# One stream of self-attention units, with the cross attention of one group fed between the units of the next

**Profiler page.** One profiled execution on the slowest core, in us unless ns is written; L12 is line 12 of the kernel. 1 busy time (PEld: TensorE's weight loads), 2 busy tenths in 40 slices (PEclk: granted clock), 3 DMA queues, 4 the chain that ended last, 5 costly groups with the idle time before them and its releaser, 6 DMA issues.

```text
span 3122.7 us, 55910 instructions
## 1 busy us (share of the span) xinstructions
PE 2862.7 (92%) x20538; PEld 2119.8 (68%) x20538; DVE 2285.1 (73%) x6971; ACT 1915.1 (61%) x5383; POOL 1234.7 (40%) x1065
## 2 busy tenths in 40 slices
PE   6778999998999998999998999998999998999897
PEld 2566776676676676676676776676776676776675
DVE  3987777786777786777786777786777696677687
ACT  3336777546777546777545777655777645777643
POOL 1534445233445243444343444342444343444431
PEclk8889999999999999999999999999999999999999
DMA  2000000000000000000000000000000000000000
GB/s 72 23 1 29 1 1 2 29 1 30 1 1 1 22 8 30 1 1 1 22 8 29 1 1 1 22 8 30 1 1 1 22 7 29 1 1 1 1 14 14
DMA packets 17855, 37.09 MB, mean 12 GB/s; under 512 B 1904, under 2 KB 8816, under 8 KB 17456
## 3 DMA queue, kind: packets, MB, share of 16 engines
q1 hardware_dynamic: 17584, 33.53, 3.2%
HBM read 32.47 MB, written 1.05 MB: 11 GB/s over the span
## 4 chain that ended last, share of the span: by engine, by line
PE 54%; DVE 29%; ACT 15%; issue 2%; POOL 0%; DMA 0%; SPq 0%; DVEq 0%; POOLq 0%
PE ps L787 10%; PE ps L769 8%; ACT work L1060 8%; PE ps L757 7%; PE ps L798 6%; PE ps L530 4%; PE ps L662 3%; PE ps L532 3%; PE ps L531 3%; DVE work L1237 3%; DVE cmx L1234 3%; PE ps L840 3%; DVE work L1387 2%; DVE big_lo L1369 2%; DVE csum L1244 2%; DVE lnbuf L1307 2%
## 5 line engine op out<-in xcount | busy, mean ns | idle before, releaser
L1572 POOL TENSOR_TENSOR work<-work,rden 128x512 f32<-128x512 f32 x768 | 782.3, 1040 | 855.4 <-DVE rden L1393 855.1
L1060 ACT ACTIVATE work<-work,nmx 128x256 f32<-128x256 f32 x1536 | 762.3, 497 | 364.2 <-DVE nmx L1387 360.8
L1387 DVE CUSTOM_DVE_ANT_0 work<-ps,maskb,rowscale 128x256 f32<-128x256 f32 x1536 | 651.0, 480 | 46.3 <-PE ps L757 46.1
L787 PE MATMUL ps<-pt,vals 128*64 128x256 f32 x3072 | 460.9, 393 | 47.9 <-ACT pt L1066 35.4
L1369 DVE TENSOR_TENSOR big_lo<-ps,big_hi 128x512 fp32r<-128x512 f32 x384 | 248.2, 687 | 246.6 <-ACT big_hi L1046 246.6
L769 PEld LDWEIGHTS ps<-ident,work 128*128 128x128 f32 x3072 | 330.5, 141 | 138.8 <-issue 100.0
L769 PE MATMUL ps<-ident,work 128*128 128x128 f32 x3072 | 418.7, 279 | 0.0
L1397 DVE COPY pt<-ps 128x512 f32<-128x512 f32 x384 | 264.2, 688 | 180.3 <-PE ps L769 180.3
L787 PEld LDWEIGHTS ps<-pt,vals 128*64 128x64 f32 x3072 | 204.3, 136 | 241.9 <-issue 87.5
L1536 POOL TENSOR_TENSOR work<-work,crec 128x1024 f32<-128x1024 f32 x112 | 213.2, 1903 | 341.7 <-DVE crec L1246 339.5
L757 PE MATMUL ps<-big_hi 64*128 64x256 f32 x1536 | 258.0, 331 | 40.5 <-DVE big_lo L1369 37.4
(11 more groups left out here) (222 smaller groups left out, 5512.4 us busy)
## 6 DMA issues: line engine op xcount, KB each, us to landing
stage<-in_wv SPq DMA_DIRECT2D x6, 512.0 KB, 7.1
wo<-in_wo SPq DMA_DIRECT2D x6, 512.0 KB, 3.9
stage<-in_cqT SPq DMA_DIRECT2D x6, 512.0 KB, 4.6
stage<-in_co SPq DMA_DIRECT2D x6, 512.0 KB, 6.0
stage<-in_w SPq DMA_DIRECT2D x12, 256.0 KB, 2.9
stage<-in_wq SPq DMA_DIRECT2D x5, 512.0 KB, 5.1
stage<-in_wk SPq DMA_DIRECT2D x5, 512.0 KB, 5.9
stage<-in_mask SPq DMA_DIRECT2D x8, 256.0 KB, 2.7
```

Source lines behind the costliest of these rows:

```text
L787: m = pe.matmul(ps[64 * h:64 * h + 64, 0:SEQ], V[:, 2 * b + kt, e], T[:, 512 * h + 256 * kt:512 * h + 256 * kt + 256], start=kt == 0, stop ...
L1060: e = act.activation(P4[:, a, h, :], P4[:, a, h, :], ACT.Exp, bias=nmx[:, x, c:c + 1], scale=-1.0, accum_out=den[:, x, c:c + 1])
L1387: k = dve.tensor_tensor_reduce(P4[:, a, h, :], ps[:, 256 * a:256 * a + 256], maskb[:, n, :], rowscale[:, n:n + 1], BIG, ALU.add, ALU.min, ...
L1572: pool.tensor_tensor(P4[:, a, :, :], P4[:, a, :, :], r, ALU.mult).then_inc(up("pool_nm", l, u, a), 1)
```

**Starting point.**

| what | before |
|---|---|
| median of 3 runs | 3128.22 us (3127.46 to 3133.24) |
| the profiled execution's own time | 3124.95 us |
| its span in the profile | 3122.7 us |
| TensorE matmul busy | 2862.7 us, 92% of the span, 20538 instructions |
| VectorE busy | 2285.1 us, 73% |
| ScalarE busy | 1915.1 us, 61% |
| GpSimd busy | 1234.7 us, 40% |
| chain that ended last, by engine | TensorE 54%, VectorE 29%, ScalarE 15% |

**Reference program.**

```python
def step(t, p):                      # six layers, H = 16 heads of D = 64
    skv, sq, sow, sob, ckv, cq, cow, cob, w1, b1, w2, b2, pg, pb = p
    tn = _ln(t, norm_g, norm_b)
    t = _mha(tn, tn, skv, sq, sow, sob, tgt_mask) + t      # 256 keys
    tn = _ln(t, norm_g, norm_b)
    t = _mha(src, tn, ckv, cq, cow, cob, src_mask) + t     # 64 keys, src = context
    tn = _ln(t, pg, pb)
    t = t + (jax.nn.relu(tn @ w1 + b1) @ w2 + b2)          # 128 -> 512 -> 128
    return (t, None)

x = _L0_xattn_ref(x, ctx_512, ctx_512, ...)   # gated cross attention, layer norm
x = _L1_xattn_ref(x, ctx_512, ...)            # cross attention, one head
x = _L2_xattn_ref(ctx_512, x, mask, ...)      # scan of step over six layers
x = _L3_xattn_ref(x, ctx_512, ...)            # softmax over tokens, layer norm
```

**Patch.** The whole run becomes one stream of 384 units (six layers of four groups of 16 units). When the units of a group are over, a background chain for this group starts: layer norm, folded keys, values, four cross tiles, layer norm, feed-forward, next layer norm. Its steps are placed between the units of the next group, one step at each of two ticks per unit. In the first block, groups 0 and 1 go ahead of the first unit, and groups 2 and 3 are fed between units of layer 0. The output projection is made unit by unit into one PSUM bank that is held for a group's 16 units, instead of at the end of a group. Folded keys are made for one group at a time (128 columns per matmul, four times as many), and the values' product serves both batches of a group (half as many). Self attention and cross attention get buffers of their own; projected queries and keys are kept for two head pairs. The weights of the next layer are split into halves and loaded inside the stream.

```diff
-        big_hi = sb("big_hi", [128, 8192], F32R)
-        big_lo = sb("big_lo", [128, 8192], F32R)
-        vals = sb("vals", [128, 8192])
...
+        qk_hi = sb("qk_hi", [128, 2, 2, GTOK], F32R)
+        qk_lo = sb("qk_lo", [128, 2, 2, GTOK], F32R)
+        V = sb("V", [128, GT, 1024])
+        oT = sb("oT", [128, 2, SEQ])
+        hT = sb("hT", [128, 4, GTOK])
+        C_hi = sb("C_hi", [128, NHP, 4, NCTX], F32R)
+        C_lo = sb("C_lo", [128, NHP, 4, NCTX], F32R)
+        Vp = sb("Vp", [128, 2, NHP, DM])
...
+        cwork = sb("cwork", [128, 1024])
+        cpt = sb("cpt", [128, 1024])
...
+    def tiles(l, g, gap):
+
+        at = dict(cs=0, ce=1, cn=2, ct=4, co=5)
+        hj = None
+        for tick in range(gap * (GT - 1) + at["co"] + 1):
+            steps = []
+            for step in ("ct", "co", "cs", "ce", "cn"):
+                i, rest = divmod(tick - at[step], gap)
+                if rest == 0 and 0 <= i < GT:
...
+                        steps.append((step, l, g, i))
+            yield steps
+        return hj
...
+    def cross(l, g, gap):
+        if l >= 0:
+            yield from beside(layer_norm(l, 1, g), [[]] + list(folded(l, g)))
+        else:
+            yield from folded(l, g)
+        yield [("vt", l, g, 0)]
+        yield [("vt", l, g, 1)]
+        hj = yield from tiles(l, g, gap)
+        if l < 0:
+            yield from first_and_second(g, hj[0])
+            return
         j = yield from layer_norm(l, 2, g)
         yield from feed_forward(l, g, j)
...
-        back.start(values_and_weights(l))
-        cross_tiles(l, True)
...
+    back.start(cross(-1, 0, 2))
+    back.start(self_mask())
+    tick(14)
+    back.start(cross(-1, 1, 2))
+    while ("ln_d", 0, 0, 0) not in {step[:4] for step in plan}:
+        tick()
...
+    total = NLAYER * NG * 16
...
+    for k in range(total + 4):
+        slot, s = k // 16, k % 16
+        l, g, u = where(k)
+        if k < total:
+            add("sc", l, u)
+        if 1 <= k <= total:
+            add("nm", *where(k - 1)[::2])
+        if k == 0:
+            back.start(cross(-1, 2, 4))
+        tick()
+        if 2 <= k < total + 2:
+            add("tu", *where(k - 2)[::2])
+        if k >= 4:
+            add("op", *where(k - 4)[::2])
+        if 3 <= k < total + 3:
+            add("va", *where(k - 3)[::2])
+        if s == 3 and slot:
+            back.start(cross(*where(k - 16)[:2], 4 if slot < NLAYER * NG else 2))
+        if k < total:
+            if k % 2 == 0 and k + 2 < total:
+                qk(k // 2 + 1)
+            if 3 <= s < 7:
+                v(slot, 1, s - 3)
+            if 11 <= s < 15 and slot + 1 < NLAYER * NG:
+                v(slot + 1, 0, s - 11)
...
+        tick()
+    plan.extend(back.drain())
...
+                for h in range(4 * c, 4 * c + 4):
+                    par, hp = h % 2, h // 2
+                    o = C_bank(ps)[:, hp % 2, 1:3, :] if par else C_bank(ps)[:, hp % 2, 0:4:3, :]
+                    if l >= 0:
+                        w = G[:, 1024 * par + 128 * hp:1024 * par + 128 * hp + 128]
+                        pe.matmul(o, w, mHH[:, s].rearrange("p (b k) -> p b k", b=2), start=True, stop=False)
+                        m = pe.matmul(o, w, mLL[:, s].rearrange("p (b k) -> p b k", b=2), start=False, stop=True)
...
+            def op(l, u):
+                g, hp, b = unit(u)
+                if u % 16 == 0:
+                    ps, before = banks.take("out", l, g, free=("dve_out", l, g), hold=True)
+                    on.wait_ge(*at(*before))
...
                 for a in range(2):
...
+                    c = 256 * b + 128 * a
+                    m = pe.matmul(ps[:, c:c + 128], o[:, 128 * a:128 * a + 128], wo[:, hp, :], start=u % 16 == 0 and a == 0,
+                                  stop=u % 16 == 15 and a == 1)
+                m.then_inc(up("pe_op", l, u), 1)
+                if u % 16 == 15:
+                    banks.release("out", l, g)
```

**Estimate beforehand.** TensorE alone was taken to bound a layer at 436 us (415 us at 95% use); 185 us start + 6 x 436 + 65 us end = 2866 us. Predicted 2865 us, 8 in 10 between 2750 and 3000.

**After the run.** The edit cost 2.1% of the run time.

| what | before | with the change |
|---|---|---|
| median | 3128.99 us (3127.46 to 3133.24, 4 runs) | 3196.55 us (3191.1 to 3202.99, 4 runs) |
| span of the profiled execution | 3122.7 us | 3201.2 us |
| TensorE's mean granted clock | 0.977 | 0.949 |
| time at half clock, worked out | 144 us | 327 us |

The change made the kernel slower: ratio 1.0214, 95% interval 1.0189 to 1.0240. In the records the granted clock is either 1.0 or 0.5 (2.4 or 1.2 GHz), so the time at half clock is twice what the mean lacks of 1, times the span: 2 x 0.051 x 3201.2 = 327 us.

The account below looks back on a forecast made before the run.

Parts of the forecast that it names:

- That TensorE alone would bound a layer: Mixed layer: TensorE's need is 277 us self attention plus an estimated 135 us cross part, resized products included 415 us.
- The two resized products: Cross attention, per layer: value products halve, about 7 us less issue; folded keys, four times as many matmuls, about 10 us more.
- That VectorE needs 350 us of a layer and so doesn't bound: Mixed layer: VectorE needs some 350 us, below TensorE's 415 us, so it doesn't set the layer's length.
- That in-order queues cost 5%: Each layer: in-order queues and eight shared PSUM banks keep TensorE at 95% use, so 415 us become 436 us.
- The clock was taken as full: Whole run: the sum has no term for a lowered clock; 0.84 is noted only before the first unit.
- The start: Before the first unit: about 185 us instead of 250, since only two groups' cross attention precedes it.
- The end: After the last unit: one group's cross attention, feed-forward and last block stand alone, about 65 us.
- The way to the other side: Stream: late VectorE and ScalarE stall each unit, a layer stays at 480 us, exposed end, 3140 us; slower given 0.05.

Follow-up runs that it names:

- run 327: No run's label: "Over the run 327 us were at half clock" gives the half-clock time of the changed kernel, whose measured median is 3196.55 us.

**Why the prediction was wrong.**

The forecast was 2865 us, from a start of 185 us, six layers of 436 us and an end of 65 us. Measured were 3196.55 us; in the trace the start took 171 us, the first layer 512 us, the others about 484 us each, and the end behind the last unit 91 us.

**The main cause.** The kernel with the change is slower because the steps that are fed between the units stand at places in TensorE's queue where their operands aren't ready. TensorE takes its steps in order, so a cross tile's transposes that wait for GpSimd, a projection that waits for a PSUM bank which VectorE hasn't emptied, and a layer norm's transposes that wait for normalized rows hold up the units behind them: 78.8 + 11.5, 73.5 and 58.5 us in the trace. With a small wait beside them (14.4 us over the run) they are 36 us of 483 in a middle layer, all the time in which TensorE has no matmul under way there. The mixing was to take such time away; over the run it grew from 260 to 332 us. With the same work and two changes of order only (a cross tile's transposes behind the next tile's score products, and the younger chain's steps ahead of the older one's) the kernel took 3066.37 us, 130 us less and 2.0% faster than the kernel before; with a refinement of the layer norms' inverse roots left out of VectorE's work as well, 3030.69 us.

**That TensorE alone would bound a layer.** This is the step that failed. The sum reached 436 us as TensorE's own need (415 us) at a use of 95%. A middle layer took 484 us; TensorE counts as busy for 446 of 482 us there, and busy doesn't mean that it was the limit. When 22 us of matmuls per layer were left out, which by this step had to give some 130 us, the time fell by 45.5 us only, and the wait for GpSimd's division grew from 78.8 to 126.9 us. The 415 us themselves are neither confirmed nor refuted. The two resized products came out 4 us a layer dearer in busy time than forecast: 17 us more for the folded keys, put at 10, and 10 us less for the values, put at 7. No run here came below about 455 us a layer, and there, with both changes of order and the refinement left out, TensorE was busy for 441 of 456 us at clock 0.99: little idle time was left, which speaks for a need above 415 us, but doesn't show it.

The Trainium skill warns of this ("Perfetto Trace Analysis", section Identifying the Most-Contended Engine): matmul busy time is no good measure of how near TensorE is to its limit, the share of weight loads is a better one. The trace is in line with it, with weight loads busy for 69% of the span where matmuls show 90%.

**That VectorE needs 350 us of a layer and so doesn't bound.** The mean was right (353 us of 483) and said nothing of the places that matter. The layer norm of one chain and the keys and values of the next fall into the same units; in one such stretch VectorE is busy for 6.50 of 6.80 us and TensorE for 2.79. With the refinement of the inverse roots left out, some 7 us less VectorE work per layer and all matmuls kept, the kernel took 3126.35 us, 70 us less. The Trainium skill ("Perfetto Trace Analysis", section Identifying the Most-Contended Engine) calls the occupancy of VectorE a fair measure of how close it is to its limit. In the trace that is so for the stretch of 7 us (96%); the mean over a layer (73%) rightly shows room and hides the burst.

**That in-order queues cost 5%.** The right mechanism, mis-sized. 5% of a layer are 21 us. In the trace the three waits and a small one beside them make 36 us of a middle layer, and to this comes the clock.

**The clock was taken as full.** It was not in the sum at all. In a stretch of 50 us that holds two of these waits (1300 to 1350 us) the granted clock is 0.93; right behind a wait of 2.5 us it is 0.72 over 4.3 us, and right behind one of 3.7 us it is 0.54 over 3.7 us, so that it fell from 2.4 to 1.2 GHz. Over the run 327 us were at half clock, against 144 us before. With one of the three waits filled with matmuls that nobody reads, 217 us were at half clock and the kernel took 3185.37 us, 11 us less although more was computed. With the refinement of the inverse roots left out instead, the same matmuls were busy for 32 us less at 108 us less of half clock. At that rate the 183 us more at half clock are worth some 55 us, an estimate. The Trainium skill tells the same of the cause ("TensorE: Matmul & The Clock Gate", Part 1): the slow state is the default, and activity is what lifts it.

**The start.** Forecast 185 us instead of 250, measured 171 us; the 250 were misread, since the first unit of the kernel before starts at 230.4 us. But two groups of the first block were only moved: the first layer that carries them takes 512 us where the kernel before took 477, so of the 59 us that the first unit starts earlier, about 35 are given back there. The sum forgot this.

**The end.** Forecast 65 us, measured 91 us. One group's chain stands alone there and its links wait for each other; TensorE is busy for 58.41 us of the 91. From the start of the last layer on, the kernel takes 582 us instead of 511. Before, the last tiles of all four groups shared that stretch. The two changes of order don't mend this: with them it is still 568 us, while a middle layer fell from 484 to 461 us.

**The way to the other side** that the forecast named, units stalling on late fed steps at 480 us a layer with an exposed end, is what happened (484 us). Its time of 3140 us (3130 by the sum's own start and end) lacked the first layer's burden and the longer end. A slower kernel was given a chance of 5%.

So the outcome in the profiled executions is made of: 59 us won at the start, 66 us lost in the first five layers, 72 us lost in the last layer and the end. No run took the end apart; its share is read from the traces alone.

**What to carry to other kernels.**

When two stages with different limits are to be mixed, don't divide the work of an engine by the length of a layer: look, in stretches of a few microseconds, at what each engine has just ahead of every fed step, because here an in-order queue paid for the worst places (36 us of a layer) and not for the mean. Place a fed step where its operand has been ready for a while, and put one with ready operands (here the next tile's score products) ahead of one that waits; two such changes of order were worth 130 us of 3197 here. Count what is only moved, to the first layer and to the end, and look at the granted clock behind every wait of TensorE.

**What the runs showed of the hardware.**

Tiny VectorE instructions were not always tiny. The last two of the Newton step work on 128x4 elements, and over the run one of them took from 169 to 1758 ns:

```profile
L1332 DVE TENSOR_SCALAR ve<-ve x80: 169/897/1758, 112.8 to 3195.4; 128x4 f32<-128x4 f32 x80
```

From 1342.31 to 1344.20 us one of each, in turn, took 0.90 and 0.96 us while GpSimd's division was under way:

```profile
1342.11 2.07 POOL L1613 TENSOR_TENSOR work<-work,rden 128x512 f32<-128x512 f32 x2 [1.65 <-DVE rden L1443]
```

Of the 80 records of L1332, 44 began with a GpSimd record under way and took a median of 898 ns, the other 36 a median of 169 ns. Each of the 44 ended within 0.03 us of the end of a GpSimd record, as if it had to wait for it. With the Newton step (the refinement of the inverse roots) left out, VectorE's busy time fell by 43 us over the run; the row normalization behind it took over a part of the waiting (a mean of 590 instead of 342 ns each). The Trainium skill has a rule that fits ("SBUF — State Buffer", Who interferes with whom): a VectorE instruction in one of the 2-port modes, which a tensor_scalar can take, and a GpSimd instruction exclude each other for the whole instruction, and so do, by the lock on the shared ports, one with two inputs in SBUF and a GpSimd instruction that reads SBUF. The trace agrees in that the long records end with GpSimd's; in which mode L1332 ran it doesn't show, and that this is the cause was not tried by an experiment of its own.
